# Dividing attention sums on VectorE between two turns of 32x32 blocks, instead of turning them with TensorE transposes

## What was changed

The sums are no longer copied by ACT (except in the padded layer L0, where ACT still copies them into another order of tokens) nor turned by PE. DVE turns them in blocks of 32x32, straight from PSUM, so that within each block tokens lie on partitions and one head's 16 channels and its sum lie along the row. It takes the reciprocals, multiplies, and writes the quads 0 and 1 side by side into rows of 32 (16 channels each) and quad 2 into a second slab. A second turn of 32x32 blocks puts channels back on partitions, and that is what PE projects, with weights re-ordered by head to 128 rows. The bias goes in through a row of ones in the spare half of the second slab. The chain has one step (`c`) less; the strings of pieces stay as they were. PE waits, ahead of the first T, V or W of a run, until the sums of the run before have been read from PSUM. In L4's chain the wait for the division stands behind six of the matmuls of the other half of the product.

```diff
                 def piece(kind, k):
+                    if kind in "TVW" and not taken:
+                        if q.runs:
+                            pe.wait_ge(*q.next("at_ready"))
+                        q.runs += 1
+                        taken.append(kind)
...
             def project(q, l, im):
                 for i in range(2):
-                    t0 = im * NTOK + i * 128
                     for c in range(2):
-                        last = mm(ps[:, 6, i * D:(i + 1) * D], xt[:, c, t0:t0 + 128], wp[:, LAYERS.index(l), c, :],
-                                  c == 0, c == 1)
+                        last = mm(ps[:, 6, i * D:(i + 1) * D], att[:, c, i * 128:(i + 1) * 128],
+                                  wp[:, LAYERS.index(l), c, :], c == 0, c == 1)
...
-            def back(q, im, free):
+            def back(q, free):
+                yield
                 if free == "after qkv":
                     pe.wait_ge(*q.next("v_ready"))
                 elif free:
                     pe.wait_ge(*q.next(free))
-                pe.wait_ge(*q.next("at_ready"))
-                for i in range(2):
-                    for s in range(QUADS):
-                        last = pe.transpose(ps[:, 6 + i, s * 128:(s + 1) * 128], ou[:, s, i * 128:(i + 1) * 128],
-                                            ident[:, :])
-                last.then_inc(*q.adds("back_mm"))
-                yield
+            def attended(q):
                 pe.wait_ge(*q.next("div_done"))
-                flip(q, att, 0)
-                yield
-                pe.wait_ge(*q.next("xt_ready"))
...
             def chain_b2(q, im):
-                yield from back(q, im, "side_free" if im else "after qkv")
+                yield from back(q, "side_free" if im else "after qkv")
...
                     for m in range(4, NM):
                         mm(o, h[:, m, rows_i], ffn2[:, m, 0, :], False, False)
+                    if i == 0:
+                        attended(q)
                     for c in range(2):
-                        t0 = im * NTOK + i * 128
-                        last = mm(o, xt[:, c, t0:t0 + 128], ffn2a[:, c, 0, :], False, c == 1)
+                        last = mm(o, att[:, c, i * 128:(i + 1) * 128], ffn2a[:, c, 0, :], False, c == 1)
...
                     elif kind == "V" and k == QUADS - 1:
-                        act.wait_ge(*q.to("pv_mm", QUADS))
-                        quads01 = ps[:, 4, :].rearrange("p (s t) -> p s t", s=2)
-                        quad2 = ps[:, 5, NTOK:T].rearrange("p (s t) -> p s t", s=1)
-                        for dst, src in ((ou[:, 0:2, :], quads01), (ou[:, 2:3, :], quad2)):
-                            for z, packed in by_window(dst, src) if l.pad else [(dst, src)]:
+                        if l.pad:
...
+                            for z, packed in by_window(relt[:, im, :, :], values.rearrange("p (s t) -> p s t", s=QUADS)):
                                 ins = act.activation(z, packed, ACT.Copy)
-                        ins.then_inc(*q.adds("at_ready"))
+                            ins.then_inc(*q.adds("at_ready"))
...
-            def divide(q):
-                dve.wait_ge(*q.next("back_mm"))
-                z = ps[:, 6:8, 0:QUADS * 128].rearrange("p i (h d) -> p i h d", h=HEADS)
+            def divide(q, l, im):
+                if l.pad:
+                    dve.wait_ge(*q.next("at_ready"))
+                    q.passed("pv_mm", QUADS)
+                    values, read = relt[:, im, :, :].rearrange("p s t -> p (s t)"), "ou_free"
+                else:
+                    dve.wait_ge(*q.next("pv_mm", QUADS))
+                    values, read = ps[:, 4:6, :].rearrange("p b k -> p (b k)")[:, 0:QUADS * NTOK], "at_ready"
+                turned_in = tokens_b if l in (L3, L4) else tokens_a
+                dve.transpose(turned_in, values).then_inc(*q.adds(read))
+                dve.wait_ge(*q.own(read))
+                z = turned_in.rearrange("p (s t d) -> p s t d", s=QUADS, d=32)
                 dve.reciprocal(rsum[:, :, :], z[:, :, :, HD]).then_inc(*q.adds("dve_step"))
                 dve.wait_ge(*q.own("dve_step"))
-                dve.tensor_tensor(att[:, :, 0:D].rearrange("p i (h d) -> p i h d", h=HEADS), z[:, :, :, 0:HD],
-                                  rsum[:, :, :].unsqueeze(3).to_broadcast([128, 2, HEADS, HD]),
-                                  ALU.mult).then_inc(*q.adds("div_done"))
+                share_of = rsum[:, :, :].unsqueeze(3).to_broadcast([128, QUADS, 8, HD])
+                packed = heads_of[:, :, :].rearrange("p c (t g d) -> p c g t d", t=8, g=2)
+                dve.tensor_tensor(packed[:, 0], z[:, 0:2, :, 0:HD], share_of[:, 0:2], ALU.mult)
+                dve.tensor_tensor(packed[:, 1, 0], z[:, 2, :, 0:HD], share_of[:, 2], ALU.mult)\
+                    .then_inc(*q.adds("dve_step"))
+                dve.wait_ge(*q.own("dve_step"))
+                dve.transpose(att[:, :, :].rearrange("p c t -> p (c t)"), heads_of[:, :, :].rearrange("p c t -> p (c t)"))\
+                    .then_inc(*q.adds("div_done"))
```

More of the change, by code:

```diff
@@ L146, in __init__ @@
         self.base = dict(self.seen)
+        self.runs = 0
         self.stage(0, 0)
@@ L196 @@
          "v_ready", "q_mm", "k_mm", "q_ready", "k_ready", "rel_mm", "rows_set", "half_kept", "strips_ready", "packed", "n_var", "n_rstd", "n_rows", "n_turned", "n_xt0",
-         "n_xt1", "sc_mm", "max_done", "neg_mm", "shift_done", "st_mm", "exp_done", "pv_mm", "at_ready", "back_mm",
+         "n_xt1", "sc_mm", "max_done", "neg_mm", "shift_done", "st_mm", "exp_done", "pv_mm", "at_ready", "ou_free",
          "div_done", "proj_mm", "fc1_mm", "h_ready", "fc2_mm", "stat_ready", "stat_mm", "gate_mm", "gate_in",
@@ L203 @@
            "n_k_ready", "n_v_ready", "sc_mm", "max_done", "neg_mm", "shift_done", "st_mm", "exp_done",
-           "pv_mm", "at_ready", "back_mm", "div_done", "proj_mm", "ffn2_mm", "fc1_mm", "h_ready", "gate_mm", "gate_in",
+           "pv_mm", "at_ready", "div_done", "proj_mm", "ffn2_mm", "fc1_mm", "h_ready", "gate_mm", "gate_in",
            "gate_exp", "choice_in", "choice_mm", "side_free", "turn_end", "waited"]
@@ L313, in program @@
         xn = sb("xn", 128, TT, D + 1)
-        ou = sb("ou", 128, QUADS, NTOK)
-        att = sb("att", 128, 2, D + 1)
+        heads_of = sb("heads_of", 128, 2, NTOK)
+        att = sb("att", 128, 2, NTOK)
         xt = sb("xt", CH + 1, 2, T)
@@ L347, in program @@
         rrun = sb("rrun", 128, E2)
-        rsum = sb("rsum", 128, 2, HEADS)
+        rsum = sb("rsum", 128, QUADS, 8)
         p4 = sb("p4", 128, 2, E3)
@@ L386, in program @@
         lw = sb("lw", 128, max(3 * 2 * WL, E2 * 4 * D))
-        wp = sb("wp", CH + 1, len(LAYERS), 2, D)
+        wp = sb("wp", 128, len(LAYERS), 2, D)
         late = sb("late", 128, 4 * WL)
@@ L424, in program @@
         fc2 = sb("fc2", 128, NM, D)
+        tokens_a, tokens_b = zone[:, 0:QUADS * NTOK], qn[:, :, :].rearrange("p s t -> p (s t)")
         n2, n3 = 2 * MLP, 2 * MLP + NM * 2 * D
@@ L428, in program @@
         ffn2 = rw[:, n2:n3].rearrange("p (m f n) -> p m f n", m=NM, f=2)
-        ffn2a = rw[0:CH + 1, n3:n3 + 4 * D].rearrange("p (c f n) -> p c f n", c=2, f=2)
+        ffn2a = rw[:, n3:n3 + 4 * D].rearrange("p (c f n) -> p c f n", c=2, f=2)
         cols = sb("cols", CH + 1, 2, 4)
@@ L658, in shift @@
                     for half in range(2):
-                        last = pe.transpose(ps[:, 5, half * 128:half * 128 + 128], neg[:, l.noted[s], half, :], ident[:, :])
+                        last = pe.transpose(ps[:, 5, NTOK + half * 128:NTOK + half * 128 + 128], neg[:, l.noted[s], half, :],
+                                            ident[:, :])
                     last.then_inc(*q.adds("neg_mm"))
@@ L665, in values @@
                         pe.wait_ge(*q.to("exp_done", l.per * (s + 1)))
-                    bank, t0 = (4, s * NTOK) if s < 2 else (5, NTOK)
+                    bank, t0 = (4, s * NTOK) if s < 2 else (5, 0)
                     for k in range(2):
@@ L683, in warm @@
                     elif len(valued) == 2:
-                        fill(ps[:, 5, NTOK:T])
+                        fill(ps[:, 5, 0:NTOK])
                     else:
                         fill(ps[:, 2, 0:NTOK])
+                taken = []
                 def piece(kind, k):
+                    if kind in "TVW" and not taken:
[3 more added lines that the diff above has]
+                        taken.append(kind)
                     if kind == "S":
@@ L849, in chain_a1 @@
             def chain_a1(q, im):
-                yield from back(q, im, "after qkv")
+                yield from back(q, "after qkv")
+                attended(q)
                 yield from project(q, L0, im)
@@ L908, in chain_a3 @@
             def chain_a3(q, im):
-                yield from back(q, im, "after qkv" if im == 0 or q.turn < TURNS - 1 else None)
+                yield from back(q, "after qkv" if im == 0 or q.turn < TURNS - 1 else None)
```

(71 more changed lines are left out.)

## The program it belongs to

```
L0: x += proj(attend(windows of 14 x 14, padded, with relative positions)); x += MLP(norm(x))
L1: x += proj(attend(16 x 16 grid, with relative positions))
L2: t += proj(causal attend)
    t += top-2 mixture of 8 experts (norm(t))
L3: t += proj(attend(norm(t)))
L4: t += masked expert MLP whose second half is attend(...) followed by a slice of w2
attend: out = softmax(q k^T * scale + positions) v;  out = out.reshape(tokens, 12 * 16) @ w + b
```

## The kernel as it stood

| what | value |
|---|---|
| time, median of 3 runs (range) | 1695.72 us (1690.93 to 1696.3) |
| span of the profiled execution | 1690.8 us (the lowest of the three times is 1690.93 us) |
| PE busy | 1556.5 us (92%) |
| DVE busy | 769.3 us (46%) |
| ACT busy | 531.1 us (31%) |
| POOL busy | 152.6 us (9%) |
| chain that ended last, by engine | PE 77%, DVE 14%, ACT 4%, issue 2%, SPq 1%, DMA 1% |

### Its profile

One profiled execution on the slowest core, in us unless ns is written; L12 is line 12 of the kernel. 1 busy time (PEld: TensorE's weight loads), 2 busy tenths in 40 slices (PEclk: granted clock), 3 DMA queues, 4 the chain that ended last, 5 costly groups with the idle time before them and its releaser, 6 DMA issues.

```text
span 1690.8 us, 33646 instructions
## 1 busy us (share of the span) xinstructions
PE 1556.5 (92%) x14470; PEld 1203.1 (71%) x14470; DVE 769.3 (46%) x1918; ACT 531.1 (31%) x820; POOL 152.6 (9%) x189
## 2 busy tenths in 40 slices
PE   6989999999999999999899999998999999899898
PEld 4667767777777777777777679985666666666566
DVE  4243435433455343445544434224644553564553
ACT  1223232233232323332232331113443343343342
POOL 1000001000001000000022201031120020000000
PEclk9799999999999999999999999999999899899999
DMA  9500000000000000000000336750000000000000
GB/s 287 234 2 1 1 1 1 2 2 1 1 1 2 2 2 1 1 2 1 2 20 17 126 98 193 204 156 12 1 20 10 1 20 1 10 1 1 10 1 10
DMA packets 28694, 61.72 MB, mean 37 GB/s; under 512 B 4473, under 2 KB 20828, under 8 KB 26915
## 3 DMA queue, kind: packets, MB, share of 16 engines
q1 hardware_dynamic: 19860, 49.45, 9.3%
q0 software_dynamic: 3072, 6.30, 1.3%
q10 hardware_dynamic: 5616, 3.84, 0.7%
HBM read 37.74 MB, written 21.82 MB: 35 GB/s over the span
## 4 chain that ended last, share of the span: by engine, by line
PE 77%; DVE 14%; ACT 4%; issue 2%; SPq 1%; DMA 1%; POOL 0%; ACTq 0%; DVEq 0%; POOLq 0%
PE ps L542 65%; DVE neg L1670 7%; PE ps L770 3%; ACT ring L1162 2%; PE ps L659 2%; PE ps L717 2%; PE ps L614 1%; DVE neg L1668 1%; PE ps L602 1%; PE ps L573 1%; PE ps L985 1%; DVE neg L1667 1%; DVE qm L1683 1%; DVE att L1579 1%; DVE moms L1733 1%
## 5 line engine op out<-in xcount | busy, mean ns | idle before, releaser
L1162 ACT ACTIVATE ring<-ps 128x1024 f32<-128x1024 f32 (+1 forms) x240 | 232.9, 981 | 363.3 <-PE ps L542 304.0
L1670 DVE TENSOR_REDUCE neg<-ps 128x4 f32<-128x1024 f32 x192 | 234.8, 1224 | 227.8 <-PE ps L542 227.8
L542 PE MATMUL ps<-kz,qt 32*128 32x256 f32 x1152 | 161.7, 405 | 28.2 <-DVE neg L1670 12.9
L542 PE MATMUL ps<-qm,kz 32*128 32x256 f32 x1152 | 160.4, 404 | 2.1 <-ACT ring L1162 1.1
L542 PEld LDWEIGHTS ps<-kz,qt 32*128 32x128 f32 x1152 | 90.6, 186 | 66.6 <-DVE neg L1670 31.4
L542 PE MATMUL ps<-ident 128*128 128x256 f32 x392 | 123.1, 411 | 10.5 <-DMA lw<-in_lw 9.9
L1441 POOL TENSOR_TENSOR rstds<-ves,nhalf 128x2 f32<-128x2 f32 x56 | 39.5, 705 | 1027.1 <-DVE ves L1740 1027.1
L542 PE MATMUL ps<-rw,relt 32*128 32x256 f32 (+1 forms) x864 | 119.1, 376 | 0.7 <-ACT xt L1205 0.7
L542 PE MATMUL ps<-ring,v 128*32 128x256 f32 (+1 forms) x1536 | 102.2, 376 | 7.0 <-ACT ring L1162 7.0
L542 PEld LDWEIGHTS ps<-qm,kz 32*128 32x128 f32 x1152 | 89.3, 186 | 22.0 <-issue 11.2
L542 PE MATMUL ps<-xt,lw 97*128 97x256 f32 x416 | 100.9, 394 | 3.5 <-DVE xp L1781 1.4
(11 more groups left out here) (285 smaller groups left out, 2720.0 us busy)
## 6 DMA issues: line engine op xcount, KB each, us to landing
rw<-in_moe SPq DMA_DIRECT2D x39, 384.0 KB, 3.7
rows_by_expert<-late SPq DMA_DIRECT2D x8, 1536.0 KB, 21.5
rw<-rows_by_expert SPq DMA_DIRECT2D x39, 96.0 KB, 3.0
rows_by_expert<-zone ACTq DMA_DIRECT2D x39, 96.0 KB, 3.7
lw<-in_moe SPq DMA_DIRECT2D x1, 1920.0 KB
out<-xall SPq DMA_DIRECT2D x4, 384.0 KB, 2.6
lw<-in_lw SPq DMA_DIRECT2D x2, 720.0 KB
fc<-in_fc SPq DMA_DIRECT2D x2, 576.0 KB
```

The lines of the kernel that those rows point to most:

```text
L542: return pe.matmul(o, w, m, start=start, stop=stop)
L1162: act.activation(dst, src, ACT.Exp).then_inc(*q.adds("exp_done"))
L1670: ins = dve.tensor_reduce(at, ps[:, b:b + 2, :].rearrange("p j (f k) -> p j f k", f=2), AX.X, ALU.max, negate=True)
```

## On the chip

Run time went up by 10.8%.

The changed kernel takes 1877.56 us (median, 1874.37 to 1878.63) against 1695.73 us: ratio 1.1083, 95% interval [1.1053, 1.1112]. It is 182 us slower, outside the forecast range of 1660 to 1714 us.

What follows compares the result with a forecast made beforehand. It took PE as the limit over most of the program, but a PE-DVE loop as setting the pace at attention run starts. Terms of +7, -12, +3 and -4 us, plus a few filled waits, gave about -8 us: 1688 us, between 1660 and 1714.

Steps and rivals of the forecast that it cites:

- Chain steps that come one piece earlier may fill a few more waits.: Chains one step shorter: their steps, one piece earlier, may fill a few more waits; no size of its own.
- A division takes some 2.4 us instead of 0.86 us, 1.5 us more.: On DVE between first and second row maximum: PE's turn of the maxima comes 1.5 us later where PE has nothing else.
- In L1 and L2's starts PE uses that time for the projection, which now stands earlier, so I count nothing there.: Run starts in L1 and L2: the earlier projection fills PE's time during the longer division; nothing counted.
- The padded layer's seven starts lose about 1 us each, +7 us.: Seven run starts of the padded layer: a loss of about 1 us each, +7 us.
- Removed from PE: 1.53 us in every run, 61 us in 40 runs.: Starts of attention runs: six transposes of 0.85 us and four of 0.68 us leave PE, 61 us in 40 runs.
- The hidden layers' matmuls cover the wait in stage B.: Stage B: wait covered, PE's relief counts in about half of 16 runs, -12 us; the other starts lose 3 us.
- The end, -4 us.: Program end: the product with the hidden layer no longer waits for the division, -4 us.
- The strongest way to slower, near 1715 us.: Second maximum's 1.5 us delay uncovered in 24 stage A and 8 stage B starts: up to 32 x 0.8 us; slower 0.34.

Runs made afterwards that it cites:

- division split: Changed kernel with the empty step put back; only the first 32x32 turn stays ahead of the second row maximum, the rest one step later: 1741.39 us, ratio 1.0264.

## Review

### Why the prediction was wrong

The main cause of the loss is the order, not the division. Every engine follows a fixed string of pieces of attention work, with steps of other chains of work between them. The change took one step out of each chain and left the strings as they were, so all later steps on PE, DVE and ACT came one piece early. With one empty step put back in each chain, and nothing else, the kernel took 1770.14 us instead of 1877.56 us, 107 of the 182 us. That is the price of the order beside the longer division; with a short division it was not measured. The second cause is the division, 2.7 us on DVE instead of 0.86 us, ahead of the second row maximum: the kernel before with 1.68 us of idle DVE work added to each division, and the old order, took 1779.02 us, 82 us more than its own 1697.28 us.

- **"Chain steps that come one piece earlier may fill a few more waits."** This is the step that failed, in sign and by far in size. In the strings as they were, the chains' matmuls stood in PE's waits for maxima and exponents. One piece earlier, they leave these waits open (the projection of 1.57 us had filled a wait that is now 1.32 us) and ask for inputs that DVE has not made yet: PE's waits for exponents grew from 13.6 to 24.0 us, and waits for the choice masks (10.1 us) and for group norm moments (5.3 us) appeared; all three went back with the empty step. With the projection alone left early, the kernel took 1793.43 us: 23 of the 107 us are the projection's place, 84 that of the steps behind it. The diff showed the missing step. The prediction gave it no term of its own: the terms it names add up to -6 us and its sum says about -8, which leaves a gain of some 2 us for it.
- **"A division takes some 2.4 us instead of 0.86 us, 1.5 us more."** Nearly right: 2.7 us, 1.8 us more. The turns took 0.97 us for 768 columns and 0.71 us for 512, where 0.92 and 0.6 us were estimated from the rate of a row maximum.
- **"In L1 and L2's starts PE uses that time for the projection, which now stands earlier, so I count nothing there."** Wrong. In half of these 16 starts PE's order has the turn of the maxima ahead of the projection: in one of them PE idled 1.31 us where the transposes had stood, and then 1.84 us for the second maximum, until 487.78 us, and the projection came only then. In the other half the projection comes first, but it needs the division's result and waits for it (0.22 and 1.48 us in two of them). The 16 intervals that begin with these starts grew by 85.9 us in the changed kernel, and by 53.8 us with the step put back, where nothing had been counted. A part of the price is the clock: behind the wait of 1.84 us the granted clock was at its half level of 1.2 GHz for 5.3 us, and the projection took 2.77 us instead of 1.57 us. This price of a stall was missing in every term of the sum.
- **"The padded layer's seven starts lose about 1 us each, +7 us."** The loss was there and far too small: the seven intervals that begin with these starts grew by 51.5 us, and by 16.2 us with the step put back. The projection, one step early, waited up to 3.4 us for the division there.
- **Removed from PE: 1.53 us in every run, 61 us in 40 runs.** The durations were right (the ten transposes had 34.8 + 26.8 us of PE's busy time), and in sum the gain was not there. The kernel before with the longer division and all transposes, and the changed kernel with the step put back and none of them, take 967.7 and 966.9 us in stage A. Run by run they differ by up to 8 us one way and 2 us the other, so the closeness is luck; what the sums show is that the relief was not worth its length. Many of the transposes stood where PE would have waited for DVE. With step put back and division split, five matmuls per run that compute nothing lowered the time from 1741.39 to 1721.2 us and raised the mean clock from 0.949 to 0.979.
- **The hidden layers' matmuls cover the wait in stage B.** Partly right: with the step put back stage B grew by only 8.3 us, so most of the wait is covered there, but the gain that had been counted (-12 us and +3 us) did not come. In the changed kernel stage B grew by 44.9 us, the rest of it by the order.
- **The end, -4 us.** Right: from the last division's reciprocal to the end of the span it takes 10.1 us instead of 14.1 us, and the first six matmuls of the product ran while DVE divided.
- **The strongest way to slower, near 1715 us.** The mechanism named, a second maximum delayed by 1.5 us that nothing covers, was real and costs more than the 26 us given for it, the clock's part included: 82 us in the kernel before with the longer division, 73 us in the changed kernel with the step put back. It was given as the less likely case and could not have reached the measured time without the order.

What stays open: step put back, division split and busy matmuls together leave 26 us over the kernel before. PE idles no longer there than before, and its busy time is 37.5 us longer; the busy matmuls took some 103 us where the transposes had taken 61.6 us, so they may be most of what is left. Matmuls as long as the transposes were not tried. Nor was the early order with a short division, so the 107 and the 82 us can't be added up as if each stood alone. Whether the strings could be rewritten so that the shorter chains gain was not tried either.

### What to carry to other kernels

Where engines follow one fixed interleaving, the number of steps of a chain is part of the schedule: whoever takes a step out must keep an empty one or arrange the pieces anew, and should price that before the work that is saved. Before counting work that leaves a busy engine as gain, look at what it stands in: if the next thing on that engine waits for another engine anyway, it only filled the wait. An operation moved to an engine with half its time free can still cost its full length, and more, if it stands ahead of what the busy engine waits for next.

### What was not expected of the hardware

A stall can cost more than its length here. Around 1380 us the changed kernel's PE had waits of 1.59 and 1.54 us with little work between them (4.56 us busy in 8 us), and then ran 12 us at the half clock though it was busy all the time. By windows, columns as above:

```profile
1374.00:1382.00 8.00, 4.56 (x58) 2.79 (x58) 7.06 (x19) 2.54 (x3) 0.00 (x0) 0.92 0.01 2
1382.00:1394.00 12.00, 12.00 (x70) 7.21 (x70) 1.91 (x13) 2.65 (x3) 7.69 (x8) 0.50 0.23 63
```

It need not. In a padded start of the same run PE waited 3.38 us for the division, longer than either wait above, and the granted clock stayed at its full level through the wait and behind it:

```profile
307.40:310.80 3.40, 0.02 (x4) 0.04 (x1) 3.25 (x7) 0.00 (x0) 0.00 (x0) 1.00 0.00 0
310.80:313.00 2.20, 2.20 (x20) 1.95 (x24) 0.30 (x1) 0.00 (x0) 0.00 (x0) 1.00 0.04 7
```

So the length of one wait doesn't tell its price here; what decides it these runs don't show. The Trainium skill, page "TensorE: Matmul & The Clock Gate", section "Part 1: The HAM clock gate (the "warmup" mystery)", says that the clock has two levels, half and full (and a third between them for a die with three or more busy cores; here one core runs). The 0.50 and 1.00 of these windows agree; 0.92 is a mean over a window with both.

VectorE's (DVE's) turn of 32x32 blocks was no shorter than PE's transposes: 0.97 us for 768 fp32 columns out of PSUM, where six PE transposes of the same 768 columns took 0.84 to 0.88 us. The Trainium skill, page "VectorE: DVE Perf Modes", section "Rules for kernel authors", calls DVE's transpose the fastest for 32x32 blocks within a bank. The trace doesn't decide that: PE's transposes here are of 128x128, a different turn, and no run has DVE's in bf16.
